# Preparation stage of a Fourier tower: 112-row input, row-half pairs, coordinates added apart

## The chip, the cores and the metric

The kernel runs on one core of a Trainium2 chip. The metric is the device time of one execution in microseconds (us), from runs of the same program; a profiled execution of its own gives the trace that is read here. TensorE multiplies matrices into PSUM banks, VectorE and ScalarE take results out of the banks, GpSimd works on SBUF alone, and SyncE issues transfers.

## The reference

Four parts follow one another on 32 images of 64 x 64 points; only the first is touched by the change. It takes each image with two coordinate channels, lifts the three channels to 32, and runs four Fourier layers and a head:

```python
h = jnp.concatenate([x, grid], axis=-1)
h = jnp.transpose(h, (0, 3, 1, 2))
h = conv1x1(h, p_w, p_b)
for i in range(L):
    x1 = fourier_layer(h, fw[i])
    x1 = jax.nn.relu(conv1x1(x1, w1_w[i], w1_b[i]))
    x1 = conv1x1(x1, w2_w[i], w2_b[i])
    h = h + x1
h = conv1x1(h, q1_w, q1_b)
h = jax.nn.relu(h)
h = conv1x1(h, q2_w, q2_b)
```

`fourier_layer` is a two-dimensional real FFT cut to 24 x 12 modes, a 32 x 32 complex mixing for each mode, and the inverse FFT. After the tower come a latent attention with a routed feed-forward, a similarity attention over the tokens, and a memory layer that picks 16 of 4096 keys for each head and gathers their rows.

## The kernel before

The kernel never holds `h` of the tower as such. It keeps two things: `spec`, the 144 kept modes of `h` (6 pairs of y modes times 24 x modes, 128 rows of channel, part and parity, 32 images), and `qacc`, the sum that the head will need (`q1_w` applied to `h`, 2 halves of y by 2048 columns of image and x). Each Fourier layer adds to both. The stage of the change, `spectrum_of_input` (the preparation), makes their first values from the input. Its pieces:

- Loads on SyncE's queue: `const` (all constant tables), `xin` (67 rows: 64 image rows y, the grid of x, and two rows of ones, 2048 columns of image and x), nine small ones, then, after a wait for GpSimd's clearing of the block-diagonal mixers, eight blocks of `mix1` and `mix2`, and at the end layer 0's mixing weights `mixw` (4.5 MB), to whose real half GpSimd then applies signs (`sign_mixing_weights`). All engines wait for the eleven small loads together (`loads`).
- Head weights: `head_in` (lift and bias through `q1`), `head_u`, and `head_w` by 16 small matmuls (L232).
- The base share of `qacc` (L240): the weights `base` select y and multiply by `head_in`; two halves of y by four blocks of 512 columns, eight matmuls of 67 rows onto 128 columns.
- The spectrum of the bare image: a projection over y (L247, 64 rows to 24), 16 transposes (L251), the transform over x (L258), 16 transposes (L265), giving `x0t` of 24 rows.
- Spreading (L275, L278): for each of 6 `y` and 2 halves of the x modes, one matmul spreads `x0t` to 128 rows with the lift's weights (`pick_x`) and a second adds the coordinates' spectrum (`pick_c` times a constant table, repeated for 32 images); VectorE copies 384 columns into `spec`.

TensorE's steps take two PSUM banks in turn: a step waits until VectorE has taken the step before last, counted by `filled` and `taken`. Float32 matmuls run as two passes each with a weight load. Each stage is a block; the next block begins when all engines have ended the last.

Of the kernel before, what the change touches and what calls it, by code (L numbers as in the profile page):

```python
# [14 lines left out]
B = 32  # L15
S = 64
# [17 lines left out]
CONSTS = {}  # L34

# [5 lines left out]
def _tables():  # L41
# [29 lines left out]
    _part("fwd_y_in", np.concatenate([np.cos(ay).T, -np.sin(ay).T], 1) / S)  # L71
# [11 lines left out]
    for h in range(YH):  # L83
        m = np.zeros((67, 32))
        m[32 * h:32 * h + 32] = np.eye(32)
        m[64:66] = 1.0
        m[66] = grid[32 * h:32 * h + 32]
        _part(f"base{h}", m)
# [9 lines left out]
    _part("pick_mode", sel.reshape(24, -1))  # L98
# [47 lines left out]
def spectrum_of_input(nc, io, m):  # L146

    with ExitStack() as ctx:
# [7 lines left out]
        xin = sb("xin", [67, B * S])  # L156
# [4 lines left out]
        lift = sb("lift", [CH + 1, 67])  # L161
        b2all = sb("b2all", [CH, LAYERS])
        b2sum = sb("b2sum", [CH, 1])
        head_in = sb("head_in", [67, NQ])
        base = sb("base", [67, YH, NQ, 32])
        lift_x = sb("lift_x", [24, CH])
        lift_c = sb("lift_c", [12, CH])
        pick_x = sb("pick_x", [24, KYP, 4, CH])
        pick_c = sb("pick_c", [12, 4, CH])
        a0 = sb("a0", [24, B * S])  # L170
        a0t = sb("a0t", [128, PAIRS, 2, KY])
        x0 = sb("x0", [64, PAIRS, 2, KY])
        x0t = sb("x0t", [24, KX, B])
        bank = [ctx.enter_context(nc.psum_tensor(f"prep_bank{i}", [128, 512], F32)) for i in range(2)]
# [4 lines left out]
        filled = sem("prep_bank_filled")  # L179
        taken = sem("prep_bank_taken")  # L180
        made = sem("prep_weights_made")
        SMALL = 11


        HEAD_IN, HEAD_U, HEAD_W, SHARE, FWD_Y, TURN_X, FWD_X, TURN_K, SPREAD = 0, 1, 2, 3, 11, 15, 16, 18, 20

        with nc.Block() as block:
            @block.sync
            def _(sp):
                sp.dma_start(cst[:, :], io["const"]).then_inc(loads, 16)  # L190
                sp.dma_start(xin[:, :], io["xin"]).then_inc(loads, 16)
# [4 lines left out]
                sp.dma_start(lift_x[:, :], io["lift_x"].partition_broadcast(24).rearrange("p a o -> p (a o)")).then_inc(loads, 16)  # L196
# [3 lines left out]
                sp.dma_start(m["q2col"][:, :], io["q2col"]).then_inc(loads, 16)  # L200
                sp.wait_ge(zeroed, 1)
# [4 lines left out]
                load_mixing_weights(sp, io, m, 0)  # L206
# [3 lines left out]
            @block.gpsimd  # L210
            def _(pool):
                nc.gpsimd.memset(m["mix1"][:, :, :], 0.0)
                nc.gpsimd.memset(m["inv_in"][:, :, :, :], 0.0)
                nc.gpsimd.memset(m["mix2"][:, :, :], 0.0).then_inc(zeroed, 1)
                pool.wait_ge(loads, 16 * SMALL)
                pool.wait_ge(m["weights_in"], 16)
                sign_mixing_weights(pool, m)

            @block.tensor
            def _(pe):  # L220
                pe.wait_ge(loads, 16 * SMALL)
                pe.wait_ge(made, 2)

                pe.matmul(bank[HEAD_IN % 2][0:67, 0:NQ], lift[:, :], q1t[:, :]).then_inc(filled, 1)

                for l in range(LAYERS):
                    ins = pe.matmul(bank[HEAD_U % 2][0:CH, NQ * l:NQ * l + NQ], w2raw[:, l, :], q1t[0:CH, :])
                ins.then_inc(filled, 1)
                pe.wait_ge(taken, HEAD_U + 1)
                for k in range(2 * OG):  # L230
                    c = k * LAYERS * NQ
                    ins = pe.matmul(bank[HEAD_W % 2][:, c:c + LAYERS * NQ], wide[:, k % 2, k // 2].rearrange("p o y -> p (o y)"), head_u[:, :])  # L232
# [3 lines left out]
                for h in range(YH):  # L236
                    for n in range(4):
                        step = SHARE + 4 * h + n
                        pe.wait_ge(taken, step - 1)
                        pe.matmul(bank[step % 2][:, :], base[:, h].rearrange("p q y -> p (q y)"), xin[:, 512 * n:512 * n + 512])\  # L240
                          .then_inc(filled, 1)

                c, r, w = COL["fwd_y_in"]
                for n in range(4):
                    step = FWD_Y + n
                    pe.wait_ge(taken, step - 1)
                    pe.matmul(bank[step % 2][0:24, :], cst[0:64, c:c + w], xin[0:64, 512 * n:512 * n + 512]).then_inc(filled, 1)  # L247

                pe.wait_ge(taken, TURN_X)
                for q in range(PAIRS):  # L250
                    ins = pe.transpose(bank[TURN_X % 2][:, 24 * q:24 * q + 24], a0[:, 128 * q:128 * q + 128], cst[0:24, 0:24])  # L251
                ins.then_inc(filled, 1)

                pe.wait_ge(taken, FWD_X)
                for part, names in enumerate(((("fwd_x_cos", 0), ("fwd_x_sin", 1)), (("fwd_x_cos", 1), ("fwd_x_nsin", 0)))):
                    for i, (name, src) in enumerate(names):
                        k = COL[name][0]
                        ins = pe.matmul(bank[(FWD_X + part) % 2][0:64, 0:PAIRS * KY], cst[:, k:k + 64], a0t[:, :, src, :],  # L258
                                        start=(i == 0), stop=(i == 1))
                    ins.then_inc(filled, 1)  # L260

                pe.wait_ge(taken, TURN_K)
                for half in range(2):
                    for q in range(8):
                        ins = pe.transpose(bank[(TURN_K + half) % 2][0:24, 64 * q:64 * q + 64],  # L265
# [68 lines left out]

BLOCKS = 12
BM = MODES // BLOCKS
BN = BM * B  # L340
# [2072 lines left out]
```

## Time and profile before

| What | us |
|---|---|
| median of 3 runs (2967.25 to 2970.36) | 2970.06 |
| the profiled execution's own time | 2968.34 |
| its span, first to last instruction | 2966.5 |
| preparation, up to the layers' first instruction | 100.68 |
| TensorE busy over the span | 2607.7 |
| VectorE busy over the span | 1746.5 |

The span leaves out 1.8 us around the instructions. TensorE's busy time counts overlapping passes by their union, so a high share does not mean that the engine is at its peak. Times in the rows below count from the span's start.

### The profile page before, as it was taken

How to read it: one execution, taken by the hardware profiler on the slowest of the kernel's cores; microseconds unless marked ns; L12 is line 12 of the kernel's file. 1: busy time of each engine (PE TensorE's matmuls, PEld its weight loads, DVE VectorE, ACT ScalarE, POOL GpSimd, SP SyncE). 2: the span in 40 equal slices, each digit the busy share in tenths (PEclk: the TensorE clock that was granted, in tenths of full speed). 3: DMA queues.
4: the chain of work that ended last, by engine and by line, in shares of the span. 5: the costliest groups of instructions: out<-in, count | busy, mean ns of one | idle time of the engine just before them, and what ended most of it. 6: DMA issues, size and time to landing. Idle time of an engine off the chain costs nothing.

```text
span 2966.5 us, 66203 instructions
## 1 busy us (share of the span) xinstructions
PE 2607.7 (88%) x23763; PEld 1984.0 (67%) x23763; DVE 1746.5 (59%) x5017; ACT 1374.7 (46%) x2757; POOL 1166.1 (39%) x1069
## 2 busy tenths in 40 slices
PE   5999989999999898649509999999999999999997
PEld 2665665557555734423308888888888888888887
DVE  2343243325333533465587877888778878878753
ACT  0232233223222321124207766667766666677664
POOL 2010000001000000000066777777777777777774
PEclk9999979997999798558659999999999999999998
DMA  2100010001000000000331212211212211121111
GB/s 82 65 1 0 0 66 1 0 0 65 1 0 0 1 0 5 2 0 1 104 90 46 51 50 52 50 50 49 52 51 51 51 50 50 50 51 51 50 50 37
DMA packets 45615, 105.83 MB, mean 36 GB/s; under 512 B 22963, under 2 KB 23283, under 8 KB 44595
## 3 DMA queue, kind: packets, MB, share of 16 engines
q0 software_dynamic: 33792, 69.27, 9.2%
q1 hardware_dynamic: 11510, 32.30, 3.2%
q8 instruction: 206, 3.38, 0.5%
q14 instruction: 107, 0.88, 0.1%
HBM read 100.97 MB, written 0.53 MB: 34 GB/s over the span
## 4 chain that ended last, share of the span: by engine, by line
POOL 33%; issue 11%; DVE 4%; PE 2%; DMA 0%; ACT 0%; SPq 0%; POOLq 0%; DVEq 0%; ACTq 0%
POOL me_got L2100 33%; DVE me_places L1683 0%; DVE me_places L1682 0%; PE me_bank L1783 0%; PE me_bank L1769 0%; DMA me_causal<-in_causal 0%; DVE me_kv L2274 0%; DVE me_places L1684 0%; DVE me_work L2272 0%; DVE me_pos L1590 0%; DVE me_pos L1581 0%; DVE me_work L1583 0%; PE me_bank L1832 0%; PE me_bank L1868 0%; DVE me_kv L1699 0%
## 5 line engine op out<-in xcount | busy, mean ns | idle before, releaser
L2100 POOL DMA_INDIRECT me_got<-in_table,me_rows x1024 | 1079.7, 1054 | 320.8 <-issue 311.4
L1783 PE MATMUL me_bank<-me_tab,me_wt 128*128 128x128 f32 x4096 | 582.0, 286 | 33.9 <-ACT me_wt L1795 30.3
L1783 PEld LDWEIGHTS me_bank<-me_tab,me_wt 128*128 128x128 f32 x4096 | 505.9, 194 | 74.1 <-issue 51.4
L1769 PEld LDWEIGHTS me_bank<-me_split,me_spread 128*128 128x128 bf16 x6144 | 394.4, 99 | 69.2 <-issue 4.1
L1795 ACT ACTIVATE me_wt<-me_bank 128x512 f32<-128x512 f32 x512 | 305.6, 597 | 287.6 <-PE me_bank L1774 280.7
L1769 PE MATMUL me_bank<-me_split,me_spread 128*128 128x128 bf16 x6144 | 435.6, 222 | 0.4 <-DVE me_split L1740 0.4
L1789 ACT ACTIVATE me_penalty<-me_bank,me_threshold 128x512 bf16<-128x512 f32 x512 | 348.7, 681 | 82.3 <-PE me_bank L1759 78.7
L370 POOL TENSOR_SCALAR mixw<-mixw,const 128x4608 f32<-128x4608 f32 x4 | 47.7, 11926 | 685.4 <-DMA mixw<-in_mixw 685.4
L570 PE MATMUL bank<-relu,head_now 128*128 128x512 f32 x512 | 273.3, 626 | 0.0
L578 PEld LDWEIGHTS bank<-const,relu 128*128 128x128 f32 x1536 | 201.7, 192 | 91.8 <-issue 91.8
L1774 PE MATMUL me_bank<-me_penalty,me_minus 128*128 128x512 bf16 x512 | 198.1, 387 | 36.0 <-issue 36.0
L1295 POOL MEMSET sa_ones<- 128x1 f32 x1 | 0.1, 99 | 576.6 <-POOLq L1155 576.6
L1759 PE MATMUL me_bank<-me_steps_t,me_spread 128*128 128x128 bf16 x2048 | 201.1, 222 | 1.1 <-ACT me_steps_t L1728 1.1
L578 PE MATMUL bank<-const,relu 128*128 128x96 f32 x1536 | 197.3, 271 | 0.0
L1691 ACT ACTIVATE me_got<-me_got,me_wts 128x128 f32<-128x128 f32 x512 | 174.8, 392 | 31.6 <-DMA me_got<-in_table,me_rows 31.6
L539 PE MATMUL bank<-zt,const 48*64 48x512 f32 x1024 | 144.4, 616 | 23.7 <-DVE qacc L725 7.8
L787 ACT ACTIVATE relu<-bank 128x512 f32<-128x512 f32 x128 | 76.5, 598 | 170.5 <-PE bank L539 170.5
L797 DVE TENSOR_SCALAR relu<-bank 128x512 f32<-128x512 f32 x128 | 88.4, 691 | 109.9 <-PE bank L539 109.9
L570 PEld LDWEIGHTS bank<-relu,head_now 128*128 128x128 f32 x512 | 80.4, 192 | 108.5 <-issue 108.5
L1759 PEld LDWEIGHTS me_bank<-me_steps_t,me_spread 128*128 128x128 bf16 x2048 | 138.6, 99 | 1.4 <-ACT me_steps_t L1728 1.4
L459 PE MATMUL bank<-spec,mixw 64*64 64x32 f32 x2304 | 122.9, 290 | 17.1 <-DVE head_now L806 17.1
L459 PEld LDWEIGHTS bank<-spec,mixw 64*64 64x64 f32 x2304 | 122.5, 222 | 19.9 <-issue 19.9
(320 smaller groups left out, 3932.3 us busy)
## 6 DMA issues: line engine op xcount, KB each, us to landing
mixw<-in_mixw SPq DMA_DIRECT2D x4, 4608.0 KB, 13.8
me_got<-in_table,me_rows POOLq DMA_INDIRECT x1024
me_got<-in_spread SPq DMA_DIRECT2D x1, 2048.0 KB, 7.4
const<-in_const SPq DMA_DIRECT2D x1, 594.5 KB
xin<-in_xin SPq DMA_DIRECT2D x1, 536.0 KB
me_got<-in_table,me_rows_cls POOLq DMA_INDIRECT x32, 2.6
out_h<-h SPq DMA_DIRECT2D x1, 512.0 KB, 4.4
tok_const<-in_tok_const SPq DMA_DIRECT2D x1, 194.0 KB, 2.4
```

The lines of the kernel that those rows point to most:

```text
L459: ins = pe.matmul(ring[(j + mem) % 4][rows, B * i:B * i + B], mixf[rows, mode], specf[rows, B * mode:B * mode + B])
L539: ins = pe.matmul(ring[(j + h + PHASE) % 4][o:o + 64, :], cst[r, c:c + 64], zt[r, og])
L570: ins = pe.matmul(qb[i][:, :], hw[:, NQ * k:NQ * k + NQ].rearrange("p q y -> p (q y)"), r[:, k % 4], start=(og == 0), stop=(og == OG - 1))
L578: ins = pe.matmul(yb[og % 2][:, 96 * p:96 * p + 96], r[:, k % 4, 128 * p:128 * p + 128], C(f"fwd_y{i}"), start=(i == 0 and p == 0), stop=( ...
L1691: ins = act.activation(got[:, hd, j, :], got[:, hd, j, :], ACT.Copy, scale=wts[:, side, hd, j:j + 1])
L1759: ins = pe.matmul(bank[MARK[n % 2]][:, 128 * i:128 * i + 128], spread[:, 4 * (n % BATCHES) + i, :], steps_t[:, tokens(n)])
L1769: pe.matmul(bank[DS[n % 2]][:, 128 * i:128 * i + 128], spread[:, 4 * (n % BATCHES) + i, :], split[k][:, tokens(n)], start=(i == 0 and k == ...
L1774: pe.matmul(bank[DS[n % 2]][:, :], minus[:, :], penalty[:, n % 2], start=False, stop=True).then_inc(ds_full, 1)
L1783: ins = pe.matmul(o, wt[:, n % 2, 128 * i:128 * i + 128], tab[:, d, 4 * b + i, :], start=(b == 0 and i == 0), stop=(b == BATCHES - 1 and i ...
L1789: act.activation(penalty[:, n % 2], bank[MARK[n % 2]][:, :], ACT.Relu, bias=threshold[:, 0:1], scale=-BIG).then_inc(penalty_made, 1)
L1795: act.activation(wt[:, n % 2], bank[DS[n % 2]][:, :], ACT.Exp).then_inc(wt_made, 1)
L2100: pool.indirect_dma_start(got[:, hd, j, :], None, io["table"], bass.IndirectOffsetOnAxis(rows[:, side, hd, j:j + 1], 0)).then_inc(gathered ...
```

## The change

`xin` is laid out in 112 rows: image rows 0 to 31 with the grid and two rows of ones in rows 0 to 34, zeros, image rows 32 to 63 with the same three rows in 64 to 98, zeros. The first projection uses all 112 rows, with zeros in its table where the extra rows lie. The base share of one block of 512 columns becomes two matmuls, one for each half of y, each on its own half of the array's rows (0 to 34 and 64 to 98) and into its own bank. `x0t` and `pick_x` exist twice, at rows 0 to 23 and 64 to 87 (ScalarE makes the second `x0t`), and spreading is two such matmuls for each `y`. The coordinates' spectrum is made once, as `coords` of 144 columns, and VectorE adds it, repeated over images, when it takes a spread block out of its bank. Eight banks are used in place of two. The order changes: on the queue `xin` goes first and `mixw` goes ahead of the mixer blocks; GpSimd clears both mixers before `inv_in`; TensorE runs the first projection ahead of the head weights, the first share ahead of the x transform, `head_w` ahead of the second transposes, and the other three shares behind these.

```diff
-        xin = sb("xin", [67, B * S])
+        xin = sb("xin", [XROWS, B * S])                       # XROWS = 112
-        bank = [... for i in range(2)]
+        bank = [... for i in range(8)]
+        HEAD, FWD, SHARE = bank[0], bank[1:3], bank[3:7]
+        COORDS = bank[7]
...
-                sp.dma_start(cst[:, :], io["const"]).then_inc(loads, 16)
                 sp.dma_start(xin[:, :], io["xin"]).then_inc(loads, 16)
+                sp.dma_start(cst[:, :], io["const"]).then_inc(loads, 16)
...
+                load_mixing_weights(sp, io, m, 0)
                 sp.wait_ge(zeroed, 1)
                 for i in range(4):
...
-                load_mixing_weights(sp, io, m, 0)
...
+                def share(n):
+                    if n == 2:
+                        pe.wait_ge(taken, FIRST_SHARE_OUT + 1)
+                    if n == 3:
+                        pe.wait_ge(taken, SHARES_OUT + 1)
+                    for h in range(YH):
+                        rows = slice(64 * h, 64 * h + 35)
+                        ins = pe.matmul(SHARE[2 * (n % 2) + h][:, :], base[rows].rearrange("p q y -> p (q y)"), xin[rows, 512 * n:512 * n + 512])
+                    ins.then_inc(filled, 1)
...
-                    pe.matmul(bank[step % 2][0:24, :], cst[0:64, c:c + w], xin[0:64, 512 * n:512 * n + 512]).then_inc(filled, 1)
+                    pe.matmul(FWD[n % 2][0:24, :], cst[0:XROWS, c:c + w], xin[:, 512 * n:512 * n + 512]).then_inc(filled, 1)
...
+                pe.matmul(COORDS[:, 0:MODES_IN], pick_c[:, :, :].rearrange("p a o -> p (a o)"), cst[0:12, k:k + MODES_IN]).then_inc(filled, 1)
+                share(0)
...
+                for n in range(1, 4):
+                    share(n)
+                pe.wait_ge(twin_taken, 2)
+                pe.wait_ge(made, 6)
+                pe.wait_ge(taken, SHARES_OUT + 5)
                 for y in range(KYP):
+                    if y >= 2:
+                        pe.wait_ge(taken, SPREAD_OUT + 2 * y - 3)
                     for half in range(2):
-                        pe.matmul(... pick_x[:, y] ..., x0t[:, 12 * half:12 * half + 12, :] ..., start=True, stop=False)
-                        pe.matmul(... pick_c ..., grow(cst[0:12, kk:kk + 12], 2, B), start=False, stop=True).then_inc(filled, 1)
+                        rows = slice(64 * half, 64 * half + 24)
+                        ins = pe.matmul(SHARE[2 * (y % 2) + half][:, 0:384], pick_x[rows, y].rearrange("p a o -> p (a o)"),
+                                        x0t[rows, 12 * half:12 * half + 12, :].rearrange("p k b -> p (k b)"))
+                    ins.then_inc(filled, 1)
...
+            @block.scalar
+            def _(act):
+                for half in range(2):
+                    act.wait_ge(taken, X0T_OUT + half)
+                    act.activation(x0t[64:88, :, 16 * half:16 * half + 16], FWD[half][0:24, :]..., ACT.Copy).then_inc(twin_taken, 1)
...
-                        dve.tensor_copy(m["spec"][:, y, 12 * half:12 * half + 12, :]..., bank[step % 2][:, 0:384])
+                        dve.tensor_tensor(m["spec"][:, y, 12 * half:12 * half + 12, :],
+                                          SHARE[2 * (y % 2) + half][:, 0:384].rearrange("p (k b) -> p k b", b=B),
+                                          grow(coords[:, y, 12 * half:12 * half + 12], 2, B), ALU.add).then_inc(taken, 1)
```

## Rows read from the trace of the kernel before

**Rows 1.** Busy time by stage, preparation's two parts: stretch, its us, engines, clock, DMA.

```profile
0.00:27.00 27.00, 0.00 (x0) 0.00 (x0) 0.00 (x0) 0.00 (x0) 6.33 (x7) 1.00 0.25 74
27.00:100.60 73.60, 66.45 (x154) 34.44 (x154) 21.14 (x42) 0.32 (x1) 11.93 (x1) 1.00 0.13 55
```

**Rows 2.** Waits of the first 110 us on VectorE: us, times, longest.

```profile
DVE b2sum L284 <- DMA q2col<-in_q2col: 27.0, 1, 27.0
```

**Rows 3.** Timeline of SyncE's queue: start us, us, what is issued.

```profile
1.20 0.33 SPq L191 DMA_DIRECT2D xin<-in_xin  x1
...
11.06 0.42 SPq L200 DMA_DIRECT2D q2col<-in_q2col  x1
...
23.87 0.43 SPq L363 DMA_DIRECT2D mixw<-in_mixw  x1
```

**Rows 4.** DMA packets from 7 to 23 us.

```profile
DMA packets 872, 0.49 MB, mean 31 GB/s; under 512 B 820, under 2 KB 820, under 8 KB 820
```

**Rows 5.** DMA share and rate from 2.0 to 4.6 us.

```profile
2.00:4.60 2.60, 0.00 (x0) 1.00 0.59 213
```

**Rows 6.** DMA issues by line: KB each, us to landing.

```profile
tok_const<-in_tok_const SPq DMA_DIRECT2D x1, 194.0 KB, 2.4
```

**Rows 7.** SyncE's queue, first and last of thirteen loads from 1453 us.

```profile
1453.19 0.35 SPq L2106 DMA_DIRECT2D me_got<-in_pk_w  x1
...
1459.63 0.43 SPq L2118 DMA_DIRECT2D me_causal<-in_causal  x1
```

**Rows 8.** Preparation by line: passes, busy us, mean ns, idle before.

```profile
L275 PE MATMUL prep_bank<-x0t,pick_x 24*128 24x384 f32 x24 | 17.9, 849 | 0.6 <-DVE x0t L326 0.6
L278 PE MATMUL prep_bank<-const,pick_c 12*128 12x384 f32 x24 | 17.8, 842 | 0.0
L240 PE MATMUL prep_bank<-xin,base 67*128 67x512 f32 x16 | 14.0, 1071 | 0.0
...
L247 PE MATMUL prep_bank<-xin,const 64*24 64x512 f32 x8 | 7.0, 1056 | 0.0
L232 PE MATMUL prep_bank<-head_u,wide 32*128 32x16 f32 x32 | 7.0, 370 | 1.4 <-DVE head_u L305 1.4
...
L332 DVE COPY spec<-prep_bank 128x384 f32<-128x384 f32 x12 | 6.7, 558 | 25.0 <-PE prep_bank L278 25.0
L313 DVE COPY qacc<-prep_bank 128x512 f32<-128x512 f32 x8 | 5.5, 692 | 8.7 <-PE prep_bank L240 8.7
...
L258 PE MATMUL prep_bank<-a0t,const 128*64 128x192 f32 x8 | 2.8, 534 | 0.7 <-DVE a0t L319 0.7
...
L251 PE MATMUL prep_bank<-const,a 24*128 24x24 f32 x16 | 1.9, 277 | 0.8 <-DVE a L317 0.8
```

**Rows 9.** Timeline around the preparation's end, and GpSimd's sign change.

```profile
38.75 11.93 POOL L370 TENSOR_SCALAR mixw<-mixw,const 128x4608 f32<-128x4608 f32 x1 [31.87 <-DMA mixw<-in_mixw]
...
99.22 0.56 DVE L332 COPY spec<-prep_bank 128x384 f32<-128x384 f32 x1 [2.00 <-PE prep_bank L278]
...
100.68 0.23 DVE L802 COPY w_now<-mix 128x128 f32 x1 [0.90 <-DVEq L810]
```

**Rows 10.** Timeline of TensorE in the similarity attention.

```profile
1350.24 0.97 PE L1305 MATMUL sa_bank<-sa_ft 64*128 64x416 f32 x4
```

**Rows 11.** Timeline of TensorE: 384-column passes in preparation and in a layer.

```profile
97.70 1.48 PE L278 MATMUL prep_bank<-const,pick_c 12*128 12x384 f32 x2
...
381.27 7.98 PE L501 MATMUL bank<-mixed,w_now 128*128 128x384 f32 x24 [0.85 <-DVE mixed L757]
```

**Rows 12.** TensorE's granted clock by stretch, and L1186's start.

```profile
1298.00:1302.00 4.00, 4.00 (x7) 0.50 0.00 0
...
1306.00:1310.00 4.00, 3.90 (x39) 1.00 0.00 0
...
428.00:432.00 4.00, 4.00 (x13) 0.92 1.02 442
...
1298.95 8.92 PE L1186 MATMUL ff_bank<-ff_hid,ff_w 128*64 128x455 f32 x20
```

More of the change, by code:

```diff
@@ L34 @@
 CONSTS = {}
+XROWS = 112
 def _part(name, array):
@@ L226, in _ @@
                 for l in range(LAYERS):
-                    ins = pe.matmul(bank[HEAD_U % 2][0:CH, NQ * l:NQ * l + NQ], w2raw[:, l, :], q1t[0:CH, :])
+                    ins = pe.matmul(COORDS[0:CH, 256 + NQ * l:256 + NQ * l + NQ], w2raw[:, l, :], q1t[0:CH, :])
                 ins.then_inc(filled, 1)
[L229 to L232, printed above, removed]
+                pe.wait_ge(taken, A0_OUT + 3)
@@ L233, in _ @@
+                for q in range(PAIRS):
+                    ins = pe.transpose(FWD[0][:, 24 * q:24 * q + 24], a0[:, 128 * q:128 * q + 128], cst[0:24, 0:24])
                 ins.then_inc(filled, 1)
                 pe.wait_ge(made, 4)
[L236 to L241, printed above, removed]
@@ L257, in _ @@
                         k = COL[name][0]
-                        ins = pe.matmul(bank[(FWD_X + part) % 2][0:64, 0:PAIRS * KY], cst[:, k:k + 64], a0t[:, :, src, :],
+                        ins = pe.matmul(FWD[1 - part][0:64, 0:PAIRS * KY], cst[:, k:k + 64], a0t[:, :, src, :],
                                         start=(i == 0), stop=(i == 1))
                     ins.then_inc(filled, 1)
-                pe.wait_ge(taken, TURN_K)
+                pe.wait_ge(made, 5)
+                for k in range(2 * OG):
+                    c = k * LAYERS * NQ
+                    ins = pe.matmul(HEAD[:, c:c + LAYERS * NQ], wide[:, k % 2, k // 2].rearrange("p o y -> p (o y)"), head_u[:, :])
@@ L298, in _ @@
-                ins.then_inc(made, 1)
+                        ins = dve.tensor_copy(wide[:, h, :, 2 * a:2 * a + 2, :], grow(eye[:, :, (a + h) % 2, :], 3, 32))
+                ins.then_inc(made, 1)
+                for part in range(2):
+                    dve.wait_ge(filled, FWD_X + part)
+                    dve.tensor_copy(x0[:, :, part, :], FWD[1 - part][0:64, 0:PAIRS * KY].rearrange("p (q k) -> p q k", k=KY)).then_inc(taken, 1)
+                dve.wait_ge(filled, COORD_HAT)
+                dve.tensor_copy(coords[:, :, :].rearrange("p y k -> p (y k)"), COORDS[:, 0:MODES_IN]).then_inc(taken, 1)
@@ L324, in _ @@
[L324 to L327 removed]
+                                  grow(cst[0:88, c:c + 24], 2, CH), grow(lift_x[:, :], 1, 24), ALU.mult).then_inc(made, 1)
+                dve.wait_ge(filled, FIRST_SHARE)
+                for h in range(YH):
+                    dve.tensor_copy(m["qacc"][:, h, 0:512], SHARE[h][:, :]).then_inc(taken, 1)
@@ new lines, in _ @@
+                for half in range(2):
+                    dve.wait_ge(filled, TURN_K + half)
+                    dve.tensor_copy(x0t[0:24, :, 16 * half:16 * half + 16],
+                                    FWD[half][0:24, :].rearrange("p (b k) -> p k b", k=32)[:, 0:KX]).then_inc(taken, 1)
+                dve.wait_ge(filled, HEAD_W)
+                dve.tensor_copy(m["head_w"][:, :, :].rearrange("p l (k q) -> p l k q", q=NQ),
+                                HEAD[:, 0:256].rearrange("p (k l q) -> p l k q", l=LAYERS, q=NQ)).then_inc(taken, 1)
@@ L338 @@
+MODES_IN = KYP * KX
 BLOCKS = 12
```

152 lines of the change are left out of this document (70 added, 82 removed).

## The prediction

> **What bounds the kernel now.** I read the times by stage first, then the waits of the first stage, then its transfers, then its instructions by line, and last the places later in the kernel where a form occurs that the change brings in. The stages follow one another: each is a block that ends when all its engines have ended, so time taken out of the first stage, the preparation, moves everything behind it forward and nothing else. Preparation is the first 100.6 of 2966.5 us, in two parts: 27.0 us in which neither TensorE nor VectorE does anything, then 73.6 us in which TensorE is busy 66.5 [rows 1].
>
> The first part is one wait: VectorE's first instruction is released after 27.0 us by the last small load [rows 2]. That load, q2col, was issued by 11.5 us, so it is late by something ahead of it: xin, issued at 1.2 us, 536 KB in 67 rows of 8 KB [rows 3]. From 7 to 23 us the queue moves 31 GB/s, and 52 of its 872 packets are not under 8 KB [rows 4]: one row of xin each 16/52 = 0.308 us, one after the other. 67 of them last 20.6 us. The 128 rows of const before it came at 213 GB/s [rows 5]. So xin crawls along one path, and the small loads that share it stand behind it.
>
> The second part is TensorE's own program, in order, with VectorE emptying two banks behind it. Two 384-column passes at its end last 1.48 us, the second 0.84 with its drain, so they start 0.64 apart; L501's passes of the same 384 columns take 7.98/24 = 0.33 [rows 11]: the engine runs at the 1.2 GHz level in the preparation. (The granted-clock column reads 1.00 there [rows 1]; I take that for the lack of a record and trust the pitch.) The costly lines are the spreading, L275 and L278, 17.9 + 17.8 us, and the base share, L240, 14.0; VectorE's copies of them, 6.7 and 5.5, fit beside [rows 8]. The last copy into spec ends at 99.78, and the next block's first instruction is at 100.68 [rows 9].
>
> **The change part by part.**
>
> *Loads.* xin grows to 112 rows, 112 x 8 KB = 896 KB; const goes from 1189 columns to 1157, 594.5 KB to 578.5. 128 rows came as a broad stream, 67 did not; tok_const's 194 KB landed 2.4 us after issue, 81 GB/s at least, over three times xin's rate [rows 6]. 112 is a multiple of 16 as 128 is, and I take it that it goes broad too. Together 1.51 MB take 7.1 us at 213 GB/s [rows 5] and 3.4 at the 442 GB/s that a large load reaches [rows 12]; from 2.0 us on that ends at 5.4 to 9.1, middle 7.2, and with 2.4 to land 9.6. Issuing: thirteen loads took 6.87 us where nothing blocked them, 0.53 each [rows 7]; eleven end at 0.74 + 5.8 = 6.5, and 2.4 us later is 8.9. I take 9.5 in place of 27.0: 17.5 us less. Bounds: issue at 0.40 each, as the first of those thirteen with its gap, gives 7.5; q2col issued as late as now, 11.48, plus 2.4 gives 13.9. A rule of the Trainium skill (DMA: Bandwidth & Descriptors, section "Why a DMA increments its semaphore by 16 and not by 1") says that such a load runs on as many engines as the largest number up to 16 that divides its row count: one for 67, sixteen for 112. The trace agrees for 67; by the rule xin would be 7 rows an engine, an estimated 7 x 0.308 = 2.2 us.
>
> *The moved loads.* The mixing weights' load passes SP's wait for the cleared mixers and the eight mixer blocks. Issued at 6.5 in place of 23.87, it lands some 14.9 us later (now issued at 23.87, signed from 38.75), at 21; GpSimd's 11.9 us of sign changes end at 33 [rows 3, 9]. The blocks queue behind it and land before 30. The new preparation ends near 45, so all this costs nothing; if the load stayed where it was, the sign change would end at 50.7 and cost 5. The swapped clears take GpSimd as long as before.
>
> *TensorE's program, counted from the last load, at 1.2 GHz.* First projection, four calls as L247: 7.0, with nothing ahead of it but VectorE's two bias additions (they no longer gate it). Base and head weights as now: 0.9. Transposes as L251: 1.9. Coordinates' spectrum, one call of 144 columns, 2 x 144 x 1.67 ns = 0.5 plus its weight load: 0.7. First share pair 1.75; fwd_x as L258 2.8; head_w as L232 7.0; second transposes (also sixteen) 1.9; three more share pairs 5.3. With 0.1 for the wait on the last a0 copy and 0.15 at the start, 29.5 [rows 8].
>
> A pair is two calls on row halves, each onto all 128 columns and a bank of its own. L1305 later has just that form, 64-row halves of 416 columns: four passes, a pair, take 0.97 us at the full clock [rows 10], where four passes in a row would take 4 x 0.35 = 1.39 plus the tail. So a pair costs one call: 14.0/8 = 1.75 for 512 columns, 2 x 0.64 = 1.28 for 384. The four pairs replace eight calls, the six spreading pairs replace 24 (twelve pick, twelve coordinates).
>
> Spreading waits until all share copies are out: a drain of 0.2 (L240's 1.071 for a pass less the 14.0/16 = 0.875 between them), 2 x 0.69 and gaps, 1.7 [rows 8], so it starts at 31.2. Each y is 1.28 on TensorE and two additions on VectorE. An addition of a spread column block is not in this trace in this shape; the copy it replaces takes 0.558 [rows 8], and I bound it by 0.44 (the columns at 0.96 GHz with a little overhead) and 0.69 (a 512-column copy). With 0.558: two and gaps are 1.22. With two buffers, one round of two y is 1.28 + 0.2 + 1.2 + 0.07 = 2.75, so 1.37 for each y and 9.2 in all. The end: 40.4 after the loads, in place of 99.78 - 27.0 = 72.8. That is 32.4 us less; the addition's bounds move it by -0.5 and +1.6.
>
> Costed at nothing: the wide copies, pick_x and coords on VectorE lie under head_w's 7.0 us (they would add 2.7 if TensorE waited), and ScalarE's two twin copies of x0t with its table load under the three share pairs (0.6 if not; ScalarE is idle in the preparation [rows 1]). New waits on VectorE: the first share is copied before x0t, with about 4 us to spare.
>
> *The clock.* Later in the kernel it rose about 4 us into L1186's 128-row passes: 0.50 in 1298 to 1302, 1.00 in 1306 to 1310 [rows 12]; it stayed down through L240's 14 us of 67-row passes [rows 8]. The first projection is now 112 rows and opens the stage with 7 us of unbroken passes; before it was 64 rows. I think it somewhat likelier than not that the clock rises in it. Then its last 2.4 us halve (-1.2), and so do head weights, transposes, coordinates, the first share and fwd_x until it falls again (-0.4, -0.9, -0.3, -0.85, -1.4): about -5; nothing at the lower end, and -8.5 if it lasts through head_w. The Trainium skill (TensorE: Matmul & The Clock Gate, Part 1) has it that a TensorE kept busy is given the full clock; L240 here was busy and was not, so I put no more weight on the page than on the row.
>
> *Sum.* The profiled execution took 2968.34, its span 2966.5, and it lies 1.7 under the median, 2970.06. 2968.34 - 17.5 - 32.4 - 5 = 2913.4; on the median's scale 2915.
>
> **The rivals.**
> 1. The clock stays at 1.2 GHz through the preparation, as now: no -5, 2920. For it: it never rose here in 70 us of work.
> 2. The pairs run one call after the other: 4 x 1.75 + 6 x 1.28 = 14.7 more, 2930 to 2935. Against it: L1305; for it: those halves have 64 rows, these 35 and 24.
> 3. xin doesn't do what it is laid out for: 112 rows still go one by one, 112 x 0.308 = 34.5 us, loads in at some 41, 31.5 more: 2947 to 2952. Against it: const and tok_const.
> 4. Slower than before: the layers lose the clock. In layer 1 it is up again in 428 to 432 (0.92 [rows 12]), with L466's passes. Were the rise in layer 0 missed after the new preparation, the layer work at half clock would cost 1 us for each 2 us; it decides from about 110 us of missed full clock, when it eats the 55, and 250 us missed would give 3040. Nothing in the change touches those passes.
>
> **How the numbers follow.** Forecast 0.46, rival 1 0.33, rival 2 0.06, rival 3 0.06, rival 4 0.02, the rest (landing near 14 us, or the clock up through head_w) 0.07. Predicted 2915. Low: loads at 7.5 (-2), clock through head_w (-3.5), and a run's scatter of 1.7 to 3: 2907. High: rival 1 with the loads at 13.9 is 2925, plus the addition's 1.6 and scatter, and the nearer edge of rival 2: 2931. A change within 0.2%, 6 us, cannot be told from none here. Faster by more: all but rival 4 and a little, 0.97; within 0.01; slower 0.02.
>
> **What would show it.** VectorE's first instruction at 8 to 14 us, and no single-file 8 KB packets. Share pairs 1.75 us apart (0.9 to 1.45 if the clock is up), spreading 1.25 to 1.4 per y. The first instruction of the layers at 44 to 52. The pitch of the transposes after the first projection tells the clock: 0.11 us each at 1.2 GHz. From the layers' first matmul to the end nothing longer or shorter than a run's scatter. The prediction is wrong if TensorE starts after 20 us, if a pair takes over 2.5 us, or if the span behind the preparation differs from 2866 by over 6 us.

## The result, and the profile after

| kernel | median us | range | executions | ratio to before |
|---|---|---|---|---|
| before, same chip | 2970.21 | 2967.25 to 2973.48 | 4 | |
| after | 2919.52 | 2913.70 to 2926.24 | 4 | 0.983 [0.9806, 0.9853] |
| after, second set (e1) | 2922.46 | 2917.76 to 2926.80 | 5 | 0.9841 [0.9827, 0.9854] |

The change makes the kernel 1.6 to 1.7% faster, some 47 to 51 us, and the time lies in the predicted range, 4.5 us (and in the second set 7.5) above the predicted 2915. The profiled execution took 2913.70, its span 2911.9.

The busy time in the two parts of the preparation, as in [rows 1]:

```profile
0.00:9.57 9.57, 0.00 (x0) 0.00 (x0) 0.00 (x0) 1.28 (x1) 6.34 (x7) 1.00 0.91 271
9.57:42.00 32.43, 29.36 (x132) 14.80 (x132) 20.00 (x43) 0.96 (x2) 12.44 (x1) 0.71 0.29 118
```

The dead 27.0 us are 9.57, and the 73.6 us of work behind them 32.4. The wait on the loads, against [rows 2], and SyncE's queue, against [rows 3]:

```profile
DVE b2sum L307 <- DMA q2col<-in_q2col: 9.6, 1, 9.6
```

```profile
5.21 0.42 SPq L207 DMA_DIRECT2D q2col<-in_q2col  x1
5.68 0.43 SPq L391 DMA_DIRECT2D mixw<-in_mixw  x1
```

The last small load still ends the wait, but it is issued at 5.21 in place of 11.06. From 2.0 to 5.5 us the queue moves 261 GB/s, where xin's single file moved 31 [rows 4]:

```profile
2.00:5.50 3.50, 0.00 (x0) 0.00 (x0) 0.00 (x0) 0.01 (x1) 3.50 (x1) 1.00 0.84 261
```

TensorE's timeline in the preparation (start, us, line, operation, passes), which answers to [rows 8], and its granted clock in two stretches:

```profile
9.60 5.20 PE L243 MATMUL prep_bank<-xin,const 112*24 112x512 f32 x8 [9.60 <-DMA q2col<-in_q2col]
...
15.57 1.17 PE L253 MATMUL prep_bank<-const,a 24*128 24x24 f32 x16
...
17.01 1.13 PE L235 MATMUL prep_bank<-xin,base 35*128 35x512 f32 x4
...
19.51 3.96 PE L273 MATMUL prep_bank<-head_u,wide 32*128 32x16 f32 x32
...
32.05 8.54 PE L293 MATMUL prep_bank<-x0t,pick_x 24*128 24x384 f32 x24 [1.48 <-DVE qacc L353]
```

```profile
20.00:24.00 4.00, 4.00 (x36) 3.96 (x36) 2.25 (x4) 0.00 (x0) 3.58 (x1) 0.86 0.01 4
24.00:28.00 4.00, 4.00 (x20) 2.49 (x18) 2.28 (x5) 0.96 (x2) 4.00 (x1) 0.50 0.00 0
```

The eight projection passes take 5.20 us where eight of 512 columns took 7.0 [rows 8]: the last four or so run at 2.4 GHz. The sixteen transposes take 1.17 in place of 1.9, head_w 3.96 in place of 7.0. The mean of 0.86 between 20 and 24 puts the fall to 0.50 near 22.9. From there on the passes run at 1.2 GHz again.

The end of the preparation, and the two places where GpSimd and VectorE meet (timelines of VectorE and GpSimd), against [rows 9]:

```profile
17.25 1.41 DVE L330 COPY wide<-const 32x512 f32<-32x512 f32 x4
...
20.11 0.94 DVE L338 TENSOR_TENSOR pick_x<-const,lift_x 88x768 f32<-88x768 f32 x1
...
33.81 1.02 DVE L358 TENSOR_TENSOR spec<-prep_bank,coords 128x384 f32<-128x384 f32 x2 [1.91 <-PE prep_bank L293]
...
40.63 1.02 DVE L358 TENSOR_TENSOR spec<-prep_bank,coords 128x384 f32<-128x384 f32 x2 [0.26 <-PE prep_bank L293]
42.56 0.23 DVE L830 COPY w_now<-mix 128x128 f32 x1 [0.91 <-DVEq L838]
```

```profile
20.41 12.44 POOL L398 TENSOR_SCALAR mixw<-mixw,const 128x4608 f32<-128x4608 f32 x1 [13.54 <-DMA mixw<-in_mixw]
```

The layers' first instruction comes at 42.56 in place of 100.68, 58.1 us earlier. The span behind it is 2911.9 - 42.56 = 2869.3, before 2966.5 - 100.68 = 2865.8. So of the 58.1 us, 54.6 arrive at the end. GpSimd's sign change begins 0.3 us behind pick_x and takes 12.44 us where it took 11.93. That 0.3 us turns out to matter.

### The profile page after: what moved, and what is told of

It is laid out like the page before. It is cut to its first block, busy times and chain, and to the rows that moved or that the text cites. A ratio compares the mean times of both kernels' runs of the same rounds, so it can differ in the third digit from the quotient of the medians.

```text
span 2911.9 us, 65904 instructions
## 1 busy us (share of the span) xinstructions
PE 2561.6 (88%) x23485; PEld 1969.7 (68%) x23741; DVE 1745.9 (60%) x5018; ACT 1372.1 (47%) x2757; POOL 1165.0 (40%) x1069
## 4 chain that ended last, share of the span: by engine, by line
PE 34%; POOL 7%; issue 5%; DVE 5%; ACT 0%; DMA 0%; SPq 0%; DVEq 0%; POOLq 0%; ACTq 0%; another core or an unknown queue 0%
PE me_bank L1811 13%; PE me_bank L1797 10%; POOL me_got L2128 7%; PE me_bank L1787 3%; PE me_bank L1802 1%; PE me_bank L1860 1%; PE me_bank L1963 1%; PE me_bank L1896 1%; PE me_bank L1833 1%; PE me_bank L1746 1%; PE me_bank L1871 1%; DVE me_places L1711 1%; DVE me_places L1710 1%; PE me_bank L1883 0%; PE me_bank L1847 0%
## 5 line engine op out<-in xcount | busy, mean ns | idle before, releaser
L1811 PEld LDWEIGHTS me_bank<-me_tab,me_wt 128*128 128x128 f32 x4096 | 511.4, 196 | 54.9 <-issue 34.5
L812 ACT ACTIVATE mixed_w<-bank 128x384 f32<-128x384 f32 x88 | 79.5, 903 | 117.9 <-PE bank L551 105.0
```

Source lines behind the costliest of these rows:

```text
L1811: ins = pe.matmul(o, wt[:, n % 2, 128 * i:128 * i + 128], tab[:, d, 4 * b + i, :], start=(b == 0 and i == 0), stop=(b == BATCHES - 1 and i ...
```

## The experiments

**e1: the kernel after, again.** No edit; a second profile and five more times.

> The changed kernel once more, with more runs and a second profile. The preparation gave back 58.1 us in the profile (first instruction of the layers at 42.56 instead of 100.68), the medians differ by 50.7. Theory A, the difference of 3.5 to 7 us is scatter of the memory layer (its 32 gathers a token tile, 1508.3 us before and 1511.2 after in the two profiles): the preparation ends again at 42.6 within 0.3 us, the stages from the layers to the similarity attention keep their lengths within 1 us each, the memory layer differs from 1511.2 by more than 2 us, and its deviation is that of the whole time. Theory B, something in the change makes the later stages longer: the memory layer is 1511 us or more again and the difference of the medians stays near 50.

The median is 2922.46, and this profile differs from the first. TensorE, GpSimd and VectorE in it:

```profile
17.73 2.08 PE L235 MATMUL prep_bank<-xin,base 35*128 35x512 f32 x4
...
22.49 7.00 PE L273 MATMUL prep_bank<-head_u,wide 32*128 32x16 f32 x32
```

```profile
20.30 11.93 POOL L398 TENSOR_SCALAR mixw<-mixw,const 128x4608 f32<-128x4608 f32 x1 [13.42 <-DMA mixw<-in_mixw]
```

```profile
23.09 9.07 DVE L338 TENSOR_TENSOR pick_x<-const,lift_x 88x768 f32<-88x768 f32 x1
...
49.95 0.23 DVE L830 COPY w_now<-mix 128x128 f32 x1 [0.91 <-DVEq L838]
```

Two things went otherwise. The clock was back at 1.2 GHz by the first share (2.08 us, not 1.13). And so pick_x came 3 us later, after the sign change had begun; it took 9.07 us in place of 0.94 and ended at 32.16, where the sign change ended at 32.23. The layers start at 49.95, 7.4 us later than in the first profile. Which of the two costs that could not be read from this run; e8 to e11 separate them.

**e2 to e5: why the loads came sooner.** e2 is the kernel before with the input laid out in 112 rows in memory, of which it still loads 67 in one go:

```
-  sp.dma_start(xin[:, :], io["xin"])
+  sp.dma_start(xin[:, :], io["xin"][0:67])
```

> The kernel before, with its input array in memory grown from 67 to 112 rows, of which the same 67 are loaded, so that all that lies behind it in memory moves as in the changed kernel. Theory A (scatter): time and stages as before, 2970 us, layers from 100.7 us, within 3 us. Theory B in its likeliest form (the gathered table lies elsewhere in memory and its rows come slower): preparation as before, memory layer 3 to 7 us longer, 2974 to 2977.

e3 is the kernel before with that one load cut in two, 64 rows and 3:

```
-  SMALL = 11
+  SMALL = 12
...
-  sp.dma_start(xin[:, :], io["xin"])
+  sp.dma_start(xin[0:S, :], io["xin"][0:S])
+  sp.dma_start(xin[S:67, :], io["xin"][S:67])
```

> The kernel before with one edit: the 67 rows of the input are loaded by two transfers, of 64 rows and of 3. Theory: the row count alone put the load in single file, so the first instruction of VectorE comes at 9 to 10 us in place of 27.0 and everything after it moves forward unchanged: layers from some 83 us, 2952 to 2954 us. Rival: the small loads are late because of their number and the queue's order, and the row count matters little: 25 us or more, 2968 to 2971. Second rival: the part of the gain that came from the load is taken back because the mixing weights are still issued last: GpSimd's sign change then ends after the preparation, which would show as a wait of TensorE at the layers' start.

e4 and e5 are the kernel after with one and four more rows of zeros loaded (113, 116), which no matmul reads.

> The changed kernel with one more row of zeros in the loaded input, 113 rows, a prime number; the matrix products use the first 112. Theory (a load spreads over as many engines as the largest number up to 16 that divides its rows): one path, 113 x 0.308 = 34.8 us behind 2 us of start, and the small loads that share that path with it: VectorE's first instruction at 38 to 41 us, layers from 71 to 74. Rival (what counts is that there are many rows, or that 67 is under 112): 10 us, layers from 42.6.

> The changed kernel with 116 rows of input, 4 x 29, four of them zeros behind the 112. Theory by the largest divisor: four paths, 29 x 0.308 = 8.9 us for the input, and VectorE's first instruction at 12 to 15 us. Rival, one path for whatever is not a multiple of 16: 116 x 0.308 = 35.7, first instruction at 39 to 42. Rival, it spreads anyhow: 9.6.

| kernel | rows in one load | loads in, us | layers begin, us | time, us |
|---|---|---|---|---|
| before | 67 | 27.0 | 100.0 | 2970 |
| e2 | 67 of 112 | 27.0 | 98.1 | 2968.49, ratio 1.0001 [0.9992, 1.001] |
| e3 | 64, 3 | 9.69 | 82.7 | 2951.43, ratio 0.9936 [0.9923, 0.995] |
| after | 112 | 9.57 | 41.9 | 2919.52 |
| e4 | 113 | 45.0 | 84.5 | 2954.91 (one execution) |
| e5 | 116 | 22.6 | 54.9 | 2927.63 (one execution) |

("Layers begin" is the block's start, 0.7 us ahead of its first VectorE instruction.) The row count of the one load decides. That e2's layers begin 1.9 us sooner than before's is another matter: in e2's profile TensorE's clock rose as the transform over x ended, so that the second transposes took 1.06 us where before's took 1.88, and it was back at 0.50 soon after 68:

```profile
65.59 1.06 PE L265 MATMUL prep_bank<-const,x 64*24 64x64 f32 x16 [0.44 <-DVE x L322]
```

```profile
68.00:76.00 8.00, 8.00 (x15) 4.12 (x14) 1.67 (x3) 0.00 (x0) 0.00 (x0) 0.53 0.00 0
```

e3's preparation by part:

```profile
0.00:9.69 9.69, 0.00 (x0) 0.00 (x0) 0.00 (x1) 0.00 (x0) 6.33 (x7) 1.00 0.54 130
9.69:82.70 73.01, 66.46 (x154) 34.44 (x154) 21.14 (x42) 0.00 (x0) 11.93 (x1) 1.00 0.17 66
```

One line of the kernel before, cut in two, gives 9.69 us of loads; the 73 us behind them stay as they were, and e3 is 18.0 us faster than before on its chip (2969.47). One more row than 112 brings back the single file: e4's DMA engines are busy 0.06 of their time, one of sixteen, and SyncE shows what that does to everything issued behind it:

```profile
6.00:10.00 4.00, 0.00 (x0) 0.00 (x0) 0.00 (x0) 0.00 (x0) 0.88 (x1) 1.00 0.06 27
```

```profile
1.17 13.29 SPq L198 DMA_DIRECT2D const<-in_const  x1
14.51 2.69 SPq L199 DMA_DIRECT2D lift<-in_lift  x1
```

The issue of const takes 13.29 us in e4 (0.41 in the kernel after): a load in single file blocks the queue of the engine that issues behind it. I had both times of e4 too early, the loads by 4 us and the layers by 10: q2col was issued only at 28.09, and pick_x took 8.98 us, as in e1:

```profile
58.43 8.98 DVE L338 TENSOR_TENSOR pick_x<-const,lift_x 88x768 f32<-88x768 f32 x1
```

e5's 116 rows ended between the two forecasts. Its packets of 8 KB come in fours, so four paths work; four arrive about every 0.6 us, and the wait ends at 22.6:

```profile
DVE b2sum L307 <- DMA q2col<-in_q2col: 22.6, 1, 22.6
```

The 0.6 us is not the pace of four paths as such. From 6.1 to 7.1 us most of these rows took 0.31 us, as in the single file. Behind that the mixing weights' load, issued at 5.42, travels beside them: all the DMA engines are busy from 12 to 18 us, and its rows of 36 KB, too, take some 2.7 us there and 1.36 later.

```profile
12.00:18.00 6.00, 0.00 (x0) 0.00 (x0) 0.00 (x0) 0.00 (x0) 0.00 (x0) 1.00 1.02 239
```

The rule of the Trainium skill that the prediction cites (DMA: Bandwidth & Descriptors, "Why a DMA increments its semaphore by 16 and not by 1") gives one path for 113 rows, four for 116, sixteen for 112, and the runs agree on the paths.

**e6, e7: the clock and the pairs, first try.** e6 runs the projection over the first 64 of the 112 rows, as the kernel before does (the spectrum of the second half image is left out):

```
-  cst[0:XROWS, c:c + w], xin[:, 512 * n:512 * n + 512]
+  cst[0:64, c:c + w], xin[0:64, 512 * n:512 * n + 512]
```

> The changed kernel with the first projection over rows 0 to 63 alone, as many rows as before the change; the spectrum of the second half of each image is left out. Columns, passes and order are the same. Theory: the 112-row passes brought the clock up at 12.6 us, so here it stays at 1.2 GHz to the end of the preparation: projection 7.0 us in place of 5.2, transposes 1.9 for 1.17, head_w 7.0 for 3.96, x transform 2.8 for 1.5, and the layers begin at 50 to 52 in place of 42.56. Rival: the clock rose because the stage starts with unbroken work right after the loads, whatever its rows: 42.6 again.

e7 puts both matmuls of each pair on the same rows of the array (the base share of the second half image is left out):

```
-  rows = slice(64 * h, 64 * h + 35)            # share
-  rows = slice(64 * half, 64 * half + 24)      # spreading
+  rows = slice(0, 35)
+  rows = slice(0, 24)
```

> The changed kernel with both calls of each share pair and of each spreading pair on the first half of the array's rows (rows 0 to 34 and 0 to 23), into the same banks as before; the base share of the second y half is left out (the first half's stands there), the spreading is the same. Theory (two calls on different row halves run at the same time): the three late share pairs take 3.5 us each in place of 1.75, spreading 2.56 for each y in place of 1.4: 5 + 7 us and 0.9 for the first share, layers from 54 to 56. Rival: VectorE's taking of the banks sets the pace (1.29 and 1.02 us a pair) and TensorE's share of the gain is small: under 47.

Both were slower than any theory had them: the layers begin at 58.4 (e6) and 59.2 (e7). Every pass of e6 ran at 1.2 GHz, as expected, but the main loss was another:

```profile
32.99 7.00 PE L273 MATMUL prep_bank<-head_u,wide 32*128 32x16 f32 x32 [8.24 <-DVE wide L330]
```

```profile
19.85 13.09 DVE L330 COPY wide<-const 32x512 f32<-32x512 f32 x4
```

The four copies into wide took 13.09 us (1.41 in the profile after) and ended at 32.94, just behind GpSimd's sign change (20.49 + 12.17 = 32.66); TensorE stood 8.24 us for them. (The clock column reads 1.00 up to 28 us and 0.51 from 28 to 32, so the clock had risen by then and fell while TensorE stood.) In e7 it was pick_x again, against a sign change from 20.45 to 32.38:

```profile
21.05 11.27 DVE L338 TENSOR_TENSOR pick_x<-const,lift_x 88x768 f32<-88x768 f32 x1
```

My theory had left out that GpSimd and VectorE shut each other out; e8 to e11 test this and repeat e6 and e7 without it.

**e8: the sign change waits for pick_x.**

```
   pool.wait_ge(m["weights_in"], 16)
+  pool.wait_ge(made, 6)
   sign_mixing_weights(pool, m)
```

> The kernel after, with GpSimd's sign change waiting until VectorE has made pick_x. Theory (the sign change and VectorE's copies and products from SBUF to SBUF shut each other out, and whichever starts second waits for the first to end): no VectorE instruction of the preparation takes over 1.6 us (wide 1.4 for its four together, pick_x 0.95, where the run before took 13.09 and 9.07); the sign change starts when pick_x ends, at 21 to 24 us, takes 11.9 us and ends by 36, before the layers want it; the layers' first instruction at 42 to 43 if the clock stays up to head_w, 45 to 48 if it falls before, never at 50 as in e1; the median 2 to 6 us under the kernel after in the runs where that lost the collision, so 2914 to 2919. Rival A (the long pick_x was waiting for something else, such as TensorE's late spectrum or a DMA's writes): pick_x still takes up to 9 us in some execution, and the layers start where they did. Rival B (the sign change also shuts out the additions of the spreading or the copies of the shares, so that moving it later only moves the collision): an addition or a share's copy of 4 us or more between 21 and 36 us.

```profile
24.11 11.93 POOL L399 TENSOR_SCALAR mixw<-mixw,const 128x4608 f32<-128x4608 f32 x1 [17.23 <-DVE pick_x L339]
```

```profile
22.95 0.94 DVE L339 TENSOR_TENSOR pick_x<-const,lift_x 88x768 f32<-88x768 f32 x1
...
48.46 0.23 DVE L831 COPY w_now<-mix 128x128 f32 x1 [0.91 <-DVEq L839]
```

The clock fell early here too (first share 2.08 us, head_w 7.00), and still pick_x took 0.94 us. It did in all five profiles in which the sign change came behind it (e8 to e12), which is against rival A. The copies of the shares, which read PSUM, ran beside the sign change at their usual 1.29 for two. The additions lie behind it in e8 (from 39.70, the sign change ends at 36.04); e9 has two pairs of them beside it (33.25 and 34.45), at their usual 1.02. That is against rival B. The layers start at 48.46, only 1.5 us sooner than in e1: with the clock down, most of pick_x's 9 us lay beside head_w. The median is 2916.56 (2915.67 to 2922.18), ratio 0.9819 [0.9805, 0.9832].

**e9: the mixing weights' load back behind the mixer blocks**, the one part of the change undone.

```
-  load_mixing_weights(sp, io, m, 0)
   sp.wait_ge(zeroed, 1)
   (the eight mixer blocks)
+  load_mixing_weights(sp, io, m, 0)
```

> The kernel after, with the load of the mixing weights back behind the mixer blocks, where it was before the change. My prediction had the sign change then end at 50.7 us and the layers start 5 us later than with the moved load (2920 or so). Theory now: the load is issued at about 10.3 us, lands by 25, the sign change runs from 25 to 37, after wide and pick_x (which end at 21 to 24), so nothing collides and nothing waits for it: no VectorE instruction of the preparation over 1.6 us, layers' first instruction at 42 to 48, time as e8 within 3 us, and 0 to 6 us less than the kernel after on the same chip. Rival (the sign change is needed earlier than I think): layers at 47 to 51 with the clock up, time 3 to 6 us over the kernel after.

```profile
9.56 0.43 SPq L391 DMA_DIRECT2D mixw<-in_mixw  x1
```

```profile
23.62 11.93 POOL L398 TENSOR_SCALAR mixw<-mixw,const 128x4608 f32<-128x4608 f32 x1 [16.73 <-DMA mixw<-in_mixw]
```

```profile
19.84 0.94 DVE L338 TENSOR_TENSOR pick_x<-const,lift_x 88x768 f32<-88x768 f32 x1
...
34.45 1.02 DVE L358 TENSOR_TENSOR spec<-prep_bank,coords 128x384 f32<-128x384 f32 x2 [0.18 <-PE prep_bank L293]
...
42.01 0.23 DVE L830 COPY w_now<-mix 128x128 f32 x1 [0.91 <-DVEq L838]
```

The sign change ends at 35.6, not at 50.7, and nothing waits for it. The median is 2916.30 (2911.10 to 2917.41), ratio 0.9816 [0.9803, 0.983]. Of ten executions of e8 and e9 eight lie under 2918, of nine of the kernel after two; the intervals of the ratios just overlap with e1's, so that the kernel is faster with either edit is not shown.

**e10, e11: e6 and e7 with e8's wait**, each leaving out what e6 and e7 left out.

> e8, with the projection over the first 64 of the 112 rows (the spectrum of the second half of the image is left out). It tells e6's two causes apart. Theory: the four projections at 1.2 GHz, 7.0 us for the four; transposes 1.9, first share 2.0, head_w 7.0 us as in e6; wide and pick_x 1.4 and 0.95 us, so that TensorE doesn't stand before head_w for 8 us as it did in e6; layers' first instruction at 48 to 51 against 58.4 in e6: the clock alone costs 6 to 8 us against the profile after at 42.6. Rival (the 58.4 of e6 was the clock and its longer passes alone): layers at 56 to 59 again.

> e8, with both matmuls of each pair on rows 0 to 34 of the array (the base share of the second half of the image is left out). Theory (the pairs run at the same time only when their rows lie on different halves): spreading 15 to 16 us at full clock or what the clock makes of it, against 8.5; shares 2.0 us a pair at full clock, 3.5 at 1.2 GHz; no collision, so the layers' first instruction at 51 to 56 us, against 59.2 in e7 and 42.6 after. Rival (e7's loss was mostly the collision, the pairs are worth little): layers at 43 to 48.

TensorE and VectorE in e10:

```profile
9.33 7.02 PE L244 MATMUL prep_bank<-xin,const 64*24 64x512 f32 x8 [9.33 <-DMA q2col<-in_q2col]
...
40.07 8.54 PE L294 MATMUL prep_bank<-x0t,pick_x 24*128 24x384 f32 x24 [1.48 <-DVE qacc L354]
```

```profile
48.66 1.02 DVE L359 TENSOR_TENSOR spec<-prep_bank,coords 128x384 f32<-128x384 f32 x2 [0.26 <-PE prep_bank L294]
50.59 0.23 DVE L831 COPY w_now<-mix 128x128 f32 x1 [0.91 <-DVEq L839]
```

With 64 rows every pass runs at 1.2 GHz, and the layers' first instruction comes at 50.59, where e6 had 59.09: 8.5 us of e6 were the collision, and the clock alone is worth 50.59 - 42.01 = 8.6 against e9 (0.2 of each is a later end of the loads). TensorE in e11:

```profile
32.70 10.55 PE L236 MATMUL prep_bank<-xin,base 35*128 35x512 f32 x12
44.72 15.69 PE L294 MATMUL prep_bank<-x0t,pick_x 24*128 24x384 f32 x24 [1.47 <-DVE qacc L354]
```

On one half of the rows the spreading takes 15.69 us in place of 8.54 and the three late shares 10.55 in place of 5.49. The layers start at 62.38, later than I had it, since I counted from an execution with the clock up; against e8, whose clock also fell by the first share, the pairs are worth 62.38 - 48.46 = 13.9. e7 with its collision was 2.5 us sooner than this, because its clock lasted longer: its head_w took 4.29 us, here 7.00, and ended 6.4 us sooner, at 24.74, and the collision cost less than that.

**e12: e9 with TensorE at work while the loads come.**

```
+  pe.wait_ge(twin_taken, 1)                  # a tile of ones, filled by VectorE
+  for n in range(6):
+      pe.matmul(SHARE[3][:, :], warm[:, 0:128], warm[:, :])
   pe.wait_ge(loads, 16 * SMALL)
...
-  pe.wait_ge(twin_taken, 2)
+  pe.wait_ge(twin_taken, 3)
```

> e9, with six matmuls of 128x128 by 128x512 on a tile of ones, whose result nobody reads, put on TensorE while the loads are still on their way (from 1.4 us). They cost nothing but TensorE's time before 9.5 us: at 1.2 GHz 10.5 us for the six by the projection's 0.87 us a pass, so they would end at 11.9 and cost 2.4 us if the clock didn't rise. It asks what the clock goes by in the preparation. Theory A (the granted clock follows what TensorE has done just before): it rises 3 to 6 us after the first of the six, at 4.5 to 7.5 us; they end by 9.5, the projection's eight passes take 3.5 to 4 us where they took 5.4 in e9, and if the clock stays up to head_w's end the layers' first instruction comes 1.5 to 2 us earlier than e9's 42.0, at 40 to 40.6; median 2912 to 2915. Rival B (the rise is not TensorE's doing, but comes at a time of its own): the clock still rises at 12 to 14, the projection starts at 11.9 and the layers at 44. Rival C (early up is early down: the clock stays up for a few us and is then taken back): it rises before 8 and falls before the first share, transposes 1.9, share 2.08, head_w 7.0 us as in e10; layers' first instruction at 46 to 50, median 2918 to 2924.

TensorE's timeline, and busy time with the granted clock in two stretches:

```profile
1.46 7.12 PE L241 MATMUL prep_bank<-warm 128*128 128x512 f32 x12 [1.46 <-DVE warm L310]
9.16 3.71 PE L247 MATMUL prep_bank<-xin,const 112*24 112x512 f32 x8 [0.58 <-DMA q2col<-in_q2col]
...
15.07 2.03 PE L236 MATMUL prep_bank<-xin,base 35*128 35x512 f32 x4
...
19.78 7.01 PE L277 MATMUL prep_bank<-head_u,wide 32*128 32x16 f32 x32
```

```profile
12.00:16.00 4.00, 3.85 (x33) 2.33 (x32) 3.14 (x10) 0.00 (x0) 0.00 (x0) 0.90 1.01 433
16.00:20.00 4.00, 4.00 (x13) 1.89 (x10) 1.19 (x5) 0.00 (x0) 0.00 (x0) 0.50 1.00 433
```

The twelve passes took 7.12 us, where 12 x 0.875 would be 10.5: the clock rose among them, so it is TensorE's own work that raises it (against B). The projection ran whole at 2.4 GHz, 3.71 us. But the clock was back at 1.2 GHz from 15 us on, and head_w took 7.01. The layers start at 45.88, 3.9 us later than in e9's profile: rival C, in the preparation. The median is 2923.66 (2919.05 to 2927.62), 7.4 us above e9's, 0.9844 [0.9831, 0.9858]; the preparation accounts for 3.9 of that in the profile, the rest lies behind it (see *Open*).

## Why the prediction was right, and where it failed

| step of the prediction | predicted | measured |
|---|---|---|
| loads in | 9.5 (7.5 to 13.9) | 9.57, 9.61, 9.47, 9.08 (after, e1, e8, e9) |
| spreading starts behind the loads, at 1.2 GHz | 31.2 | 30.8 (e10: 40.07 - 9.31) |
| one y of the spreading | 1.37 | (40.63 - 33.81) / 5 = 1.364 |
| chain behind the loads, at 1.2 GHz | 40.4 | 40.4 (e10: 48.66 + 1.02 - 9.31) |
| the clock gives back | 5 (0 to 8.5) | 8.3 (after), 8.4 (e9), 2.3 (e8), 0 (e10) |
| rival 2, pairs in a row | 14.7 more | 13.9 (e11 less e8) |
| rival 3, single file, loads in | 41 | 45.0 (e4, 113 rows) |
| moved load of the mixing weights | nothing | 0 (after less e9), 1.5 (e1 less e8), 4.2 (e4), 3.9 (e7) |
| span behind the preparation | 2866 | 2869.3 (after), 2871.3 (e1) |

*Loads.* Right in size and cause; e3 shows that the 18 us needed no more than another cut of the same rows. Single file starts at 113 as at 67.

*TensorE's program.* Right to 0.4 us at its own level of the clock; that the end agrees to 0.1 is luck, since the spreading started 0.4 sooner and took 0.4 longer (9.6 where 9.2 was counted). The pairs run side by side at 35 and 24 rows as L1305's do at 64 [rows 10], and the additions took 0.553 each, so the copy that they replace was the right row to price them by.

*The clock.* The choice that it rises in the 112-row projection was right: it did so there in all eight profiles of after, e1, e4, e5, e7, e8, e9 and e11, and with 64 rows it did not (e6, e10). It is not the only place, though: in e2 and e6 it rose behind the transform over x, and e2 is the kernel before in all that TensorE does, so "it never rose here in 70 us of work" was true of one execution. What I got wrong is that I priced one fate, a fall by head_w, and put its chances beside the others as if the kernel had one. The same kernel has several: up through nearly all of head_w (after, e9: 8.3 us back), or down by the first share (e8: 2.3). The first profile's fate stood in the prediction's lower end, with a part of the last 0.07. So "the layers' first instruction at 44 to 52" fits e1's 49.95 and not the first profile's 42.56, and a median over executions lies between. The Trainium skill (TensorE: Matmul & The Clock Gate, Part 1) has a busy engine at the full clock; e12 speaks against it as a rule for this work: from 16 to 20 us TensorE was busy 4.00 of 4.00 us, as the profile counts it, and its clock was 0.50.

*The moved load* is the step that failed: "all this costs nothing; if the load stayed where it was, the sign change would end at 50.7 and cost 5." Both halves are wrong. 50.7 is the old end, and the old issue at 23.87 [rows 3] was itself late because SyncE's queue stood behind xin's single file; once that was gone, the load in its old place went out at 9.56, and the sign change ended at 35.6 with 6 us to spare (e9). I had let one part of the change keep the price of a wait that another part removes. And moved forward it is not free: it starts GpSimd's 11.9 us of work just when VectorE has two pieces of work from SBUF to SBUF to do, wide and pick_x. Whichever engine starts second waits until the other is all but done: 0.94 us became 9.07 (e1), 1.41 became 13.09 (e6). That the first profile shows no loss is luck: pick_x won by 0.3 us there and by 0.02 in e5, and VectorE lost in the other four profiles with the moved load and no added wait (e1, e4, e6, e7). In e1 the loss cost 1.5 us against e8, because the clock was down as well and head_w covered the rest. Where the clock was up for most of head_w it cost more: from head_w's end to the spreading's start e4 took 12.75 us and after 8.58, e7 took 17.49 and e11 13.63, so 4.2 and 3.9. For the kernel after itself the estimate is 7.4, from where the spreading starts (39.43 behind e1's late pick_x, 32.05 in the first profile); no run of it caught that pairing.

The Trainium skill states this very rule (SBUF — State Buffer, "Who interferes with whom"): a GpSimd instruction that reads SBUF and a VectorE copy in its two-port mode, or a VectorE product of two SBUF tiles, lock each other out, and the order of issue decides who waits. The rows agree in who waits for whom, and in the PSUM reads that pass beside it; no row names the mode of wide's copies (512 columns in 0.41 us on average, where a copy of as many out of PSUM takes 0.69). I had listed wide and pick_x as covered by head_w and asked only which work hides them, not which engine reads SBUF at that time. For wide the cover itself was misread: it is head_w's weights, so it lies ahead of head_w, under the first share and the transform over x, and in e6 TensorE had to stand for it.

*The sum.* The profiled 2913.70 against 2913.4 hides two misses that cancel: the clock gave 3.3 us more, and the span behind the preparation is 3.5 longer. The medians, 2919.5 and 2922.5, are over 2915, and the mean granted clock of each execution goes with that: of after's nine the five above 2922 us have 0.895 or 0.896, the four below 2920 have 0.898 or 0.899. So where the time is longer the clock was up for less; whether those executions also lost the collision, as e1's profile did, is not shown. e8 and e9 have 2916.6 and 2916.3, but nine of their ten executions have 0.897 or more, so the lower medians can be the clock's as well as the collision's.

*Open.* What decides whether the clock lasts 3 or 10 us, and the span behind the preparation: 2865.8 before, 2869.3 after, 2871.3 in e1, 2871.9 in e8, 2867.3 in e9, 2865.4 in e10, 2878.5 in e12, all with the same code there. e1 and e8 lie just inside the 6 us beyond which the prediction called itself wrong. Much of the excess is in the memory layer; from its first load [rows 7] to the end it takes 1513.3 us before, 1516.2 after, 1517.1 in e1, 1513.4 in e9 and 1522.7 in e12. e1 was to tell scatter from an effect of the change and does not: the longer time came again there, but not in e9, which shares nearly all of the change. I have no cause for it, and it is as large as e8's and e9's gain. Rival 4, layers that lose the clock, it is not: in after the clock is up near 80.9 us (0.64 in 78 to 82), 38.3 us behind the layers' first instruction, and before the first rise on record is at 138.5, 37.8 us behind it.

## What to carry to other kernels

When one part of a change removes a wait, price every other part against the queue without that wait: the mixing weights' load was moved to solve what the new row count had solved already. Before a step is put down as hidden, ask not only which work covers it but which other engine it shuts out while it runs; an early start on an idle engine can be the costly choice. Look at more than one profile of the same kernel before its clock is read as a property of the kernel.

## What the runs showed of the hardware

- One long load whose rows go in single file holds up the engine that issues behind it: const's issue took 13.29 us in e4, 0.41 in the kernel after. Four paths moved 8 KB rows at about 0.31 us each while little else travelled, the pace of one path [rows 4], and at about 0.6 beside the mixing weights' load (e5).
- A long GpSimd instruction that reads SBUF and VectorE's work from SBUF to SBUF shut each other out: pick_x took 0.94 us ahead of the sign change and 8.98 to 11.27 behind its start (e1, e4, e7), while copies out of PSUM kept their 1.29 for two.
- In e12's one profile early work on TensorE moved the full clock and did not lengthen it: the rise came among the six early matmuls, near 5 us, and the fall at 15, where the profile after had it from about 13 to 22.9; head_w then took 7.01 us in place of 3.96.
